# One core's transformer kernel: the last feed-forward in units of expert pairs, its weights split earlier, the router among its multiplications

### What does this kernel compute?

```python
def _L3_ffn_ref(x, gate_w, gate_b, w1, b1, w3, b3, w2, b2, sw1, sb1, sw3, sb3, sw2, sb2):
    D = 128; H = 176; E = 8; K = 2
    ...
    scores = jax.nn.softmax(xf @ gate_w.T, axis=-1)
    biased = scores + gate_b
    _, idx = lax.top_k(biased, K)
    w = jnp.take_along_axis(scores, idx, axis=-1) * ROUTER_SCALE
    rw = jnp.zeros((T, E), dtype=xf.dtype).at[jnp.arange(T)[:, None], idx].add(w)
    h = jax.nn.silu((jnp.einsum('td,edh->teh', xf, w1) + b1) * (jnp.einsum('td,edh->teh', xf, w3) + b3))
    oe = jnp.einsum('teh,ehd->ted', h, w2) + b2
    y = jnp.einsum('te,ted->td', rw, oe)
    z = _expert(xf, sw1, sb1, sw3, sb3, sw2, sb2)
    return (y + z).reshape(shape)
```

```python
    out = retrieved @ Wo.T
    out = out * jax.lax.rsqrt(jnp.mean(out * out, -1, keepdims=True) + EPS) * norm_g
    gate = hidden @ gW.T + gb
    return out * gate
```

### Which lines change?

- The last feed-forward's hidden columns are laid out in tiles of 128: a pair of experts (2 x 176 columns) fills three tiles, the middle one shared by both, the shared expert two. Unused columns and rows are zero. There are 56 units.
- Its first-product weights are loaded and split into high and low parts in the second layer's feed-forward, in memory kept until the end; the token split goes by chunks.
- The shared expert comes first. The logits are multiplied after the first group, the router's steps stand among VectorE's first products, the mask's transposes after groups 6, 8, 10 and 12, and the biases come last as blocks of their own.
- The multiplications of the gate move from the last attention's output block to its preparation.
- In the first attention the value multiplications of a head's half wait for the copy of the half just before, where it was the one before that.

```diff
                 if n == 0:
-                    if u >= 2:
-                        pe.wait_ge(o_copied, u - 1)
+                    if u >= 1:
+                        pe.wait_ge(o_copied, u)
                     if u % (2 * TPC) == 0:
                         pe.wait_ge(v_done, u // (2 * TPC) + 1)
                 for e in range(2):
...
-def l1_ffn(nc, W, norm, X, xnT, ones):
+def l1_ffn(nc, W, norm, X, xnT, ones, F, fs):
 
     NB = F1 // P
     with ExitStack() as ctx:
         sb, ps, sem = stage_memory(nc, ctx, "l1f")
         wi = sb("wi", [P, 3, F1], I32)
+        w13 = sb("w13", [P, 2, TILES3, P])
         loaded = W["loads"].stage(3)
 
         def load(sp):
             sp.dma_start(wi[:, 0, :], W["L1_ffn_w_gate"]).then_inc(loaded.sem, 16)
             sp.dma_start(wi[:, 1, :], W["L1_ffn_w_up"]).then_inc(loaded.sem, 16)
             sp.dma_start(wi[:, 2, :], W["L1_ffn_w_down"]).then_inc(loaded.sem, 16)
+            sp.dma_start(w13[:, :, :, :], W["L3_ffn_w13"]).then_inc(fs["w13_in"], 16)
...
+                    if n in (3, 6):
+                        act.wait_ge(fs["w13_in"], 16)
+                        nc.scalar.activation(F["wh"][:, n // 6, :, :], w13[:, n // 6, :, :],
+                                             ACT.Copy).then_inc(fs["wh_done"], 1)
+
+            @block.gpsimd
+            def _(pool):
+                pool.wait_ge(fs["w13_in"], 16)
+                for j in range(2):
+                    pool.wait_ge(fs["wh_done"], j + 1)
+                    nc.gpsimd.tensor_tensor(F["wl"][:, j, :, :], w13[:, j, :, :], F["wh"][:, j, :, :].bitcast(F32),
+                                            ALU.subtract).then_inc(fs["wl_done"], 1)
+                pool.wait_ge(fs["wl_done"], 2)
 
...
 F3 = 176
-FB3 = F3 // 2
 N3 = E8 + 1
...
+PAIRS3 = E8 // 2
+REST3 = F3 - P
+TILES3 = 3 * PAIRS3 + 2
+
+
+def hidden_spans():
+
+    spans = []
+    for p in range(PAIRS3):
+        spans.append([(3 * p, 0, 0, P), (3 * p + 1, 0, P, F3)])
+        spans.append([(3 * p + 1, REST3, 0, REST3), (3 * p + 2, 0, REST3, F3)])
+    spans.append([(3 * PAIRS3, 0, 0, P), (3 * PAIRS3 + 1, 0, P, F3)])
+    return spans
+
+
+SPANS3 = hidden_spans()
+
+
+def l3_ffn_weights(nc, sb, sem):
+
+    F = {"wh": sb("wh", [P, 2, TILES3, P], F32R), "wl": sb("wl", [P, 2, TILES3, P], F32R)}
+    return F, {n: sem(n) for n in ("w13_in", "wh_done", "wl_done")}
+
+
+def l3_ffn(nc, W, norm, X, xnT, ident, ones, F, fs):
...
+        w2 = sb("w2", [P, N3, 2, D])
+        b13 = sb("b13", [P, 2, TILES3])
         b2 = sb("b2", [E8, D])
         sb2 = sb("sb2", [1, D])
         expert_no = sb("expert_no", [P, E8])
-        loaded = W["loads"].stage(9)
+        loaded = W["loads"].stage(7)
 
...
         norm(load)
-        wh = sb("wh", [P, 2, N3, F3], F32R)
-        wl = sb("wl", [P, 2, N3, F3], F32R)
+        wh, wl = F["wh"], F["wl"]
...
+        HT = 6
+        hT = sb("hT", [P, HT, CW])
         ab = ps("ab", [P, 2, 2, CW])
         dn = ps("dn", [P, 2, CW])
         lg = ps("lg", [P, NT, E8])
...
         ab_full, gate_done, z_done, h_done = sem("ab_full"), sem("gate_done"), sem("z_done"), sem("h_done")
         dn_full, dn_read = sem("dn_full"), sem("dn_read")
         high_done, low_done = sem("high_done"), sem("low_done")
-        GROUPS = N3 * NC
+
+        groups = [(E8, c) for c in range(NC)] + [(2 * p, c) for p in range(PAIRS3) for c in range(NC)]
+        units, unit_of, downs, downs_of = [], {}, [], {}
+        for g, (x, c) in enumerate(groups):
+            experts = (x,) if x == E8 else (x, x + 1)
+            for tile in sorted({span[0] for y in experts for span in SPANS3[y]}):
+                unit_of[tile, c] = len(units)
+                units.append((g, tile, c))
+            downs_of[g] = range(len(downs), len(downs) + len(experts))
+            downs += [(y, c) for y in experts]
+        GROUPS, UNITS = len(groups), len(units)
+        TURNED_AT = (6, 8, 10, 12)
+
+        def last_unit(g):
+            return max(u for u, unit in enumerate(units) if unit[0] == g)
+
+        def block_before(d, c):
+            return max([i for i in range(d) if (downs + [(N3, k) for k in range(NC)])[i][1] == c], default=None)
+
         with nc.Block() as block:
             @block.tensor
             def _(pe):
                 pe.wait_ge(loaded.sem, loaded.all)
...
+                pe.wait_ge(fs["wl_done"], 2)
 
                 def up(u):
-                    g, i = divmod(u, 2)
-                    x, c = divmod(g, NC)
+                    g, tile, c = units[u]
                     if u >= 2:
                         pe.wait_ge(z_done, u - 1)
...
+                    pe.wait_ge(high_done, c + 1)
+                    pe.wait_ge(low_done, c + 1)
                     for j in range(2):
                         for n, (w, xp) in enumerate(((wh, xh), (wl, xh), (wh, xl))):
-                            last = nc.tensor.matmul(ab[0:FB3, u % 2, j, :], w[:, j, x, at], xp[:, c * CW:(c + 1) * CW],
+                            last = nc.tensor.matmul(ab[:, u % 2, j, :], w[:, j, tile, :], xp[:, c * CW:(c + 1) * CW],
                                                     start=(n == 0), stop=(n == 2))
                     last.then_inc(ab_full, 1)
 
-                def down(g):
...
+                def down(d):
+                    x, c = downs[d]
+                    if d >= 2:
+                        pe.wait_ge(dn_read, d - 1)
                     for j in range(TPC):
...
+                        o = dn[:, d % 2, j * D:(j + 1) * D]
+                        for i, span in enumerate(SPANS3[x]):
+                            last = nc.tensor.matmul(o, hT[:, unit_of[span[0], c] % HT, j * P:(j + 1) * P], w2[:, x, i, :],
+                                                    start=(i == 0), stop=(i == 1))
                     last.then_inc(dn_full, 1)
 
+                def biases(c):
+                    d = len(downs) + c
+                    pe.wait_ge(dn_read, d - 1)
+                    for j in range(TPC):
+                        o = dn[:, d % 2, j * D:(j + 1) * D]
+                        nc.tensor.matmul(o, maskT[:, TPC * c + j, :], b2[:, :], start=True, stop=False)
+                        last = nc.tensor.matmul(o, ones[0:1, 0:P], sb2[0:1, :], start=False, stop=True)
+                    last.then_inc(dn_full, 1)
+
                 for g in range(GROUPS):
-                    up(2 * g)
-                    up(2 * g + 1)
+                    for u in range(UNITS):
+                        if units[u][0] == g:
+                            up(u)
+                    if g == 0:
+                        for t in range(NT):
+                            last = nc.tensor.matmul(lg[:, t, :], xnT[:, t * P:(t + 1) * P], gw[:, :], start=True, stop=True)
+                        last.then_inc(lg_full, 1)
                     if g >= 1:
...
+                        pe.wait_ge(h_done, last_unit(g - 1) + 1)
+                        for d in downs_of[g - 1]:
+                            down(d)
+                    if g in TURNED_AT:
+                        c = TURNED_AT.index(g)
                         pe.wait_ge(mask_done, 1)
...
+                        if c >= 1:
+                            pe.wait_ge(mt_read, c)
+                        for j in range(TPC):
+                            last = nc.tensor.transpose(mt[:, j * P:(j + 1) * P], mask[:, TPC * c + j, :], ident[:, :])
+                        last.then_inc(mt_full, 1)
+                pe.wait_ge(h_done, UNITS)
+                for d in downs_of[GROUPS - 1]:
+                    down(d)
+                pe.wait_ge(mt_read, NC)
+                for c in range(NC):
+                    biases(c)
 
             @block.gpsimd
             def _(pool):
...
+                for c in range(NC):
+                    at = slice(c * CW, (c + 1) * CW)
+                    pool.wait_ge(high_done, c + 1)
+                    nc.gpsimd.tensor_tensor(xl[:, at], xnT[:, at], xh[:, at].bitcast(F32), ALU.subtract).then_inc(low_done, 1)
 
             @block.scalar
             def _(act):
-                nc.scalar.activation(xh[:, :], xnT[:, :], ACT.Copy).then_inc(high_done, 1)
+                for c in range(NC):
+                    at = slice(c * CW, (c + 1) * CW)
+                    nc.scalar.activation(xh[:, at], xnT[:, at], ACT.Copy).then_inc(high_done, 1)
                 act.wait_ge(loaded.sem, loaded.all)
...
 
                 def silu(u):
-                    g, i = divmod(u, 2)
                     act.wait_ge(z_done, u + 1)
...
+                    if u >= HT:
+                        act.wait_ge(dn_full, downs_of[units[u - HT][0]][-1] + 1)
+                    nc.scalar.activation(hT[:, u % HT, :], z[:, u % 2, :], ACT.Silu).then_inc(h_done, 1)
+
+                for u in range(UNITS):
+                    g, tile, c = units[u]
                     act.wait_ge(ab_full, u + 1)
                     if u >= 2:
                         act.wait_ge(z_done, u - 1)
```

(162 more changed lines are left out.)

62 lines of the change are left out of this document (removed).

### What did one profiled run look like?

The page is one execution under the profiler, slowest core; times in us unless marked ns, Lnnn a source line. Parts: engine busy times, 40 slices in busy tenths (PEclk is TensorE's granted clock), DMA queues, the critical chain, the costliest instruction groups (busy, mean ns, idle before and its releaser), DMA issues. The chain is left out here.

```text
span 3302.0 us, 43476 instructions
## 1 busy us (share of the span) xinstructions
PE 2986.6 (90%) x15944; PEld 1844.2 (56%) x15944; DVE 2293.0 (69%) x4753; ACT 1440.2 (44%) x2587; POOL 742.9 (22%) x605
## 2 busy tenths in 40 slices
PE   5999999999977999999999999999986664677799
PEld 3766666666544555555555555555543422445576
DVE  5788888888337777777777777777645677665553
ACT  3666666666521444444444444444443112001353
POOL 1000000000001444444444444444430000443100
PEclk7999999999976999999999999999999585555798
DMA  3121221210023111111011111111000000000100
GB/s 92 25 49 25 49 44 30 49 37 9 2 58 65 39 39 38 28 39 36 20 35 39 39 39 39 39 39 39 1 8 5 7 2 1 1 1 3 30 1 13
DMA packets 40393, 95.26 MB, mean 29 GB/s; under 512 B 12262, under 2 KB 29340, under 8 KB 30620
## 3 DMA queue, kind: packets, MB, share of 16 engines
q1 hardware_dynamic: 40180, 92.48, 12.5%
HBM read 34.52 MB, written 7.34 MB: 13 GB/s over the span
## 5 line engine op out<-in xcount | busy, mean ns | idle before, releaser
L916 ACT ACTIVATE l1a_PT<-l1a_st 128x512 f32<-128x512 f32 x1024 | 596.9, 599 | 759.1 <-PE l1a_st L832 755.2
L933 DVE TENSOR_REDUCE l1a_m<-l1a_aux 128x1 f32<-128x512 f32 x1024 | 667.0, 684 | 124.8 <-PE l1a_aux L794 122.8
L441 DVE TENSOR_REDUCE l0s_mquad<-l0s_mx 128x1 f32<-128x512 f32 x1024 | 635.1, 682 | 170.0 <-PE l0s_mx L309 170.0
L883 POOL TENSOR_TENSOR l1a_acc<-l1a_acc,l1a_PT 128x1024 f32<-128x1024 f32 x224 | 569.7, 2543 | 680.3 <-ACT l1a_PT L916 680.3
L417 ACT ACTIVATE l0s_PT<-l0s_st 128x512 f32<-128x512 f32 x1024 | 528.7, 602 | 236.8 <-PE l0s_st L325 234.2
L845 PE MATMUL l1a_ov<-l1a_PT,l1a_V 128*64 128x512 f32 x2048 | 495.7, 605 | 0.0
L830 PE MATMUL l1a_st<-l1a_QA,l1a_KA 128*128 128x512 f32 x1024 | 446.9, 436 | 2.3 <-issue 2.3
L325 PE MATMUL l0s_st<-l_QS,l_KS 128*128 128x512 f32 x1024 | 438.1, 431 | 3.7 <-ACT l0s_PT L417 3.6
L309 PE MATMUL l0s_mx<-l_KS,l_QS 120*128 120x512 f32 x1024 | 415.6, 412 | 20.6 <-DMA l_KS<-qk_rows 20.6
L832 PE MATMUL l1a_st<-l1a_QB,l1a_KB 65*128 65x512 f32 x1024 | 405.3, 396 | 0.0
L794 PE MATMUL l1a_aux<-l1a_KA,l1a_QA 128*128 128x512 f32 x1024 | 398.4, 437 | 0.8 <-DVE l1a_lo L945 0.8
(11 more groups left out here) (348 smaller groups left out, 2938.9 us busy)
## 6 DMA issues: line engine op xcount, KB each, us to landing
l1a_KA<-l1a_hi SPq DMA_DIRECT2D x32, 512.0 KB, 8.0
l_QS<-qk_rows SPq DMA_DIRECT2D x64, 192.0 KB
l_KS<-qk_rows SPq DMA_DIRECT2D x64, 192.0 KB
l1a_QA<-l1a_hi SPq DMA_DIRECT2D x16, 512.0 KB, 4.6
l1a_QA<-l1a_lo SPq DMA_DIRECT2D x16, 512.0 KB, 8.7
l1a_QB<-l1a_hi SPq DMA_DIRECT2D x16, 512.0 KB, 4.6
l1a_KB<-l1a_lo SPq DMA_DIRECT2D x16, 512.0 KB, 6.5
qk_rows<-l0s_hi SPq DMA_DIRECT2D x64, 64.0 KB, 6.8
```

What stands on the lines that cost most here:

```text
L441: nc.vector.tensor_reduce(mquad[:, u % 2, tile, g:g + 1], mx[:, n % MX0, :], axis=AX.X, op=ALU.max).then_inc(mx_free[n % MX0], 1)
L883: nc.gpsimd.tensor_tensor(acc[:, h % 2, 1, :], first, PT[:, g % PT_SLOTS, :], ALU.add).then_inc(added_pool, 1)
L916: nc.scalar.activation(PT[:, g % PT_SLOTS, (u % 2) * CW:(u % 2 + 1) * CW], st[:, u % ST1, :], ACT.Exp, scale=1.0 / float(np.sqrt(HD1))).th ...
L933: nc.vector.tensor_reduce(m4[:, b, q, c:c + 1], src, axis=AX.X, op=ALU.max).then_inc(aux_read, 1)
```

### What were the times without the change?

| what | value |
|---|---|
| median of three runs | 3305.63 us |
| the profiled execution's own time | 3303.8 us |
| its span | 3302.0 us |
| TensorE busy | 2986.6 us (90%) |
| VectorE busy | 2293.0 us (69%) |
| ScalarE busy | 1440.2 us (44%) |
| GpSimd busy | 742.9 us (22%) |
| granted TensorE clock, mean of the span | 0.897 of full speed |

### Did it help?

New time over old: 0.9847, so faster.

The changed kernel takes 3252.93 us in the median of four runs (3252.55 to 3256.91), against 3304.18 us for the kernel before: a ratio of 0.9847, with a 95% interval from 0.983 to 0.9864. The span of the profiled execution fell from 3302.0 to 3250.9 us, 51.1 us.

The account below looks back on a forecast made before the run. TensorE was taken to set the pace in the last feed-forward. The terms -22.2 - 10.1 - 11.0 - 3 + 4 + 3 + 2 summed to -37.3 us, giving 3268 us from 3305.6, range 3256 to 3282.

Parts of the forecast that it names:

- 16 units fewer: Last feed-forward: packing takes units from 72 to 56 on TensorE at 1.385 us each, 22.2 us off the path.
- router and head: Last feed-forward's head: 10.1 us of router leave; VectorE's router work among first multiplications and ScalarE's table changes add 3 us.
- mask's transposes: Last feed-forward: the mask's transposes, now spread, give back about 3 us.
- third unit's wait: Last feed-forward: with two buffers, the third unit waits for the first's gate and product, 0.25 us in 16 groups, 4 us.
- gate out of the output block: Last attention: gate multiplications moved into the preparation, under VectorE's scans, remove 11.0 us of VectorE's waiting.
- weight split in the second layer's feed-forward: Second layer's feed-forward: splitting the last feed-forward's weights there adds 2 us.
- the weight split lay hidden under the router: Last feed-forward's head, kernel before: the router holds TensorE 10.1 us with the weight split hidden under it.
- The downward multiplications taken as 36 groups that stay as they are: Last feed-forward: downward multiplications stay 36 groups; 1.95 us each was read before, and no gain was counted.
- The low clock at head and tail staying about as large: Last feed-forward's head and tail: low clock (4.48 us for a late pair of units against 2.77) stays about as large.
- The stricter wait in the first attention: First attention: the new wait costs nothing, as the copy already precedes the exponentials TensorE's next scores wait for.
- The feared loss of the clock over the denser stage: Last feed-forward: denser wide multiplications bring low clock throughout, 48 us more, ending near 3316 us; slower kernel given 0.03.

### Why the kernel gained 51 us where 37 were forecast

The main cause is the packing: 56 units instead of 72, each a tile of hidden columns for one chunk of 512 tokens, on a TensorE that sets the pace. With tiles of 88 columns put back and all else kept, the kernel took 3275.4 us against 3252.9 (22.4 us by the medians, 20.5 by the ratios to the kernel before). The second is the place of the last attention's gate: with its multiplications put back in the output block it took 3264.1 us, 9 to 11 us more. The table sets the forecast, 37 us in all, beside what the chains of one profiled execution of each kernel show. A downward group is the sixteen multiplications that take one expert's hidden values of one chunk down to 128 columns. A group of a pair, in the changed kernel, is three units and the two downward groups of the pair before. Head and tail are the first and last stretch of the last feed-forward.

| term | forecast, us | measured, us |
|---|---|---|
| 16 units fewer, 1.385 us each | -22.2 | -22 (undone alone: 20.5 to 22.4) |
| wait of downward groups for Silu, 32 x 0.165 | none | -5.3 |
| biases no longer mixed into downward groups, 4 x (5.08 - 1.79 - 1.83) | none | -5.8 |
| low clock at the tail, 8.2 to 3.1 | 0 | -5.1 |
| router and head, up to the same work done | -10.1 + 3 | -7.1 (22.99 to 15.88) |
| mask's transposes, 4.95 to 4 x 0.44 | -3 | -3.2 |
| third unit's wait, 16 x 0.46 | +4 | +7.4 |
| gate out of the output block | -11.0 | -10.9 |
| weight split in the second layer's feed-forward | +2 | none seen |

The seven measured terms of the last feed-forward (all but the gate and the weight split) add up to the 41.1 us by which it became shorter.

- *The number of units* was right in mechanism and size. TensorE's slot for a unit did not grow from 88 to 128 columns (2.77 and 2.79 us for the twelve multiplications of two units).
- *The gate* was right: 11.0 us of VectorE's waiting, read from the kernel before, became 10.9 us of time.
- *The router and the head* came out in the sum as forecast: 10.1 us left, and 3 came back. From the stage's first multiplication to the end of the first downward group it is 15.88 us against 22.99, for the same work, at a low clock in both (0.68 and 0.65). That the weight split lay hidden under the router was wrong: a multiplication on VectorE took 2.97 us under GpSimd's split and 0.29 us without it, so 2.7 of the 10.1 us were the split's doing. No run moved the router or the split alone.
- *The downward multiplications taken as 36 groups that stay as they are*: this step failed. Their 1.95 us was not all multiplication. ScalarE issued the Silu behind the next unit's bias addition, it ended just as the twelve multiplications of the next two units did, and the first weight load came late, which made the group 0.17 us longer. With the Silu put first in the kernel before, the group took 1.79 us in the trace. In the changed kernel more than two units stand ahead of the downward groups, which gives the Silu time, so the change removed this wait without touching the downward part. A rival, that 88 contracted rows are dearer, fell: with 128 rows the group stayed at 1.95 us. That the whole 5.3 us is time won is read from the chain only: with the Silu put first alone the kernel took 3303.5 us against 3305.4, not beyond the interval.
- *The biases* were not in the sum at all, though the change moves them: this step failed too. As blocks of their own alone, in the kernel before, they made it 3296.4 instead of 3303.2 us; these 6.8 us hold both the mixing and a part of the tail's low clock.
- *The low clock at head and tail staying about as large*: this failed at the tail. In the kernel before it also fell on units (4.5 us for a pair that takes 2.77 at the full clock); in the changed one it fell only within the bias blocks. Where it fell before differs from execution to execution, so 5.1 us is the size in this pair of executions.
- *The third unit's wait* (two buffers, so it waits for bias addition and product of the first unit) was the right mechanism and mis-sized: 0.46 us a group where 0.25 was forecast. These two, on ScalarE and VectorE, with their handovers, outlast the second unit by 0.15 us, but the unit behind the gap also takes 1.66 us where one in a row takes 1.385. With a downward group moved into the gap the group of a pair fell from 8.20 to 7.93 us, not to 7.74, as the Silu's wait came back.
- *The weight split in the second layer* cost nothing to be seen: in that stage VectorE's wait for ScalarE was 13.1 us before and 13.0 after, though ScalarE had 3.4 us more to do.
- *The stricter wait in the first attention*, forecast at nothing, shows nothing: that stage takes 902.4 to 904.8 us in the four traces without it and 899.6 to 905.7 in the four with it.
- *The feared loss of the clock over the denser stage* did not come: from 3105.66 to 3226.84 us the granted clock was 1.00.

So the forecast missed three gains of 5 us each, all of one kind: time inside a block of TensorE's chain that was taken as its work and was a wait, a switch or a low clock. Timed runs bear out the one of the biases; those of the Silu and of the tail's clock are read from traces.

### What carries over to other kernels?

Before a repeated block's duration is put into a sum as fixed work, divide it by its instructions and compare with the same instruction elsewhere: 1.95 us for a downward group's sixteen against 0.45 for four at the tail already says that 0.15 us is something else. On an engine with two operations ready or nearly so, try first the one on which the bottleneck waits: with the Silu ahead of the bias addition the downward group fell from 1.95 to 1.79 us, though the whole kernel moved by only 1.8 us, within its interval. Where a matrix of 176 columns is cut for an array of 128, cutting across two experts (three tiles for two) saves a quarter of the units. A unit of 128 took each engine as long as one of 88, with 512 tokens in both: about 1.39 us on TensorE in both, 750 against 747 ns on VectorE, 687 against 684 ns on ScalarE.

### What did the runs show of the hardware that was not expected?

- Multiplications of 88 or 128 contracted rows alternating with ones of 8 and 1 cost about 0.19 us at each change between the two kinds (0.41 us for a pair that takes 0.22 in a row of its kind, 0.64 for four that take 0.45). Between 8 and 1 rows there is no such cost, and 128 rows in place of 88 change nothing in it.
- The granted clock fell to 0.51, the lower level of 1.2 GHz, while TensorE was busy for 6.67 of 6.71 us, with multiplications of 8 and 1 contracted rows. It fell among them in all five traces with the biases in blocks: the changed kernel, that with tiles of 88, that with a downward group between, that with the gate back in the output block, and the kernel before with the blocks alone. The Trainium skill, page "TensorE: Matmul & The Clock Gate", section "What's actually happening", gives the low level as the default that activity releases, and ties the fall to idling. The rise at the head agrees with it (0.68 in the first 15.88 us of the changed kernel's stage, 1.00 behind them). For the tail the measurement decides, since there was no idle time: TensorE was busy for all of the 3.76 us before the fall.
- In the tail with the biases mixed in, the fall differed: after the first of the four mixed groups in the kernel before, at the end of the second with the Silu put first, in the fourth with 128 rows. Whether the rows decide that or chance was not settled.
- A multiplication on VectorE of 128 x 128 values took 2.9 to 5.1 us beside GpSimd's split of the weights and ended 0.15 us behind the split's end, in all four traces where the two met. It took 0.29 us in the four where the split was elsewhere.
- Executions differ by up to 9 us before the last layer begins (2702.5 to 2711.6 us in the eight traces, in kernels that do the same work there or nearly so), which is more than the smaller terms above; they were read within the stage.
